# Moving five column operations of the quantization scales off VectorE in the last stage of a language-model tower

## Chip, cores and metric

One Trainium2 chip, one core. The metric is the device time of one execution in microseconds, the median of several runs.

## What is computed

A tower over 32 sequences of 128 tokens, width 256: a token MLP looked up by id, a causal attention block, a mixture of experts, a second attention with quantized keys and values, and last a gated MLP whose weights are ternary and whose activations are quantized to 8 bits per row. Only this last part is touched by the change:

```python
def _act_quant(x):
    scale = 127.0 / jnp.clip(jnp.max(jnp.abs(x), axis=-1, keepdims=True), 1e-05)
    xq = jnp.clip(jnp.round(x * scale), -128.0, 127.0) / scale
...
def _bitlinear(x, w):
    return jnp.einsum('bsi,oi->bso', _act_quant(x), _weight_quant(w))
gate = jax.nn.silu(_bitlinear(x, w_gate))
up = _bitlinear(x, w_up)
return _bitlinear(gate * up, w_down)
...
h = h + _L1_ffn_ref(_layernorm(h, axis=-1), ...)
```

## The kernel before

Every engine has its own program, written out by hand, and they meet by counting semaphores. `seen(engine, semaphore, i, ...)` makes an engine wait until the i-th use has been counted. There is no scheduler: the order on an engine is that of the code.

The last stage works on sequences s = 0 to 31 (128 rows on the partitions, 256 columns) and, for the normalization and the first quantization, on pairs of sequences q = 0 to 15. A loop over s is skewed: each engine does in step s the parts of several sequences.

- VectorE, step s: the product `fp` = Silu(gate) x up of s (L1617) and its largest magnitude `fmax`; the hidden scales `fpstep` and `fpinv`; then in odd steps the moments of a pair ahead (`fstats`, `fmv`, and the columns `fminus` and `fvar`, L1592 and L1593), in even steps the scales of a pair ahead (`ftop`, `fstep`, `finv`, and `fgate`, `fup`, `ffloor`, L1606 to L1610); last the add into `resid` of sequence s-2 (L1636).
- GpSimd, step s: the quantized hidden rows `fpq` and the column `fback` (L522, L524); in odd steps `frstd` and the normalized rows `fxn` (L501, L505), in even steps the quantized rows `fq` (L515).
- ScalarE, step s: Silu of s+1 into `ft` (L1175), the copy `fpT` (L1182), in odd steps the copy `fxT` (L1167).
- TensorE, step s: the rest of the gate and up products of s+1 (L943; the second half waits until product s is taken), the transposes of `fpq` (L954), in odd steps those of `fq` (L931), the down product of s-2 (L962).

The scales of pair q are made in step 2q-4. So pairs 0 and 1 have theirs before the first product, and the 14 pairs from 2 on in the even steps s = 0 to 26; the last moments are in step 25. Buffers are double or fourfold (`[:, q % 2]`, `[:, q % 4]`). Below, `fq(0)` or `finv(1)` is the instruction for pair 0 or 1.

Of the kernel before, what the change touches and what calls it, by code (L numbers as in the profile page):

```python
# [22 lines left out]
ALU = mybir.AluOpType  # L23
# [3 lines left out]
P = 128  # L27
# [6 lines left out]
EPS = 1e-5  # L34
# [5 lines left out]
def build(nc, x_t, codebook_t, tok_w1, tok_b1, tok_w2, tok_b2,  # L40
# [30 lines left out]
    with ExitStack() as ctx:  # L71
        def sb(name, shape, dt=F32, at=None):
            return (at or ctx).enter_context(nc.sbuf_tensor(name, shape, dt))

        def sem(name):
            return ctx.enter_context(nc.semaphore(name))
# [38 lines left out]
        wmean = sb("wmean", [P, 4])  # L115
        wscale = sb("wscale", [P, 4])
        winv = sb("winv", [P, 4])

        with ExitStack() as t_:
            cb = resid[:, 0:KD * ROWS // D].rearrange("p s d -> p (s d)").rearrange("p (k n) -> p k n", k=KD)  # L120
# [21 lines left out]
        with ExitStack() as m_:  # L142
# [6 lines left out]
            with ExitStack() as a_:  # L149
# [11 lines left out]
                with ExitStack() as a1_:  # L161
# [3 lines left out]
                    rstd = sb("rstd", [P, 2], at=a1_)  # L165
                    xn = sb("xn", [P, D], at=a1_)
# [34 lines left out]
        with ExitStack() as f_:  # L201
            fstats = sb("fstats", [P, 2, 6], at=f_)
            fmv = sb("fmv", [P, 2, 2, 2], at=f_)
            fvar = sb("fvar", [P, 2, 2], at=f_)
            fminus = sb("fminus", [P, 2, 2], at=f_)
# [5 lines left out]
            fstep = sb("fstep", [P, 4, 2], at=f_)  # L211
            finv = sb("finv", [P, 2, 2], at=f_)
            fgate = sb("fgate", [P, 4, 2], at=f_)
            fup = sb("fup", [P, 4, 2], at=f_)
            ffloor = sb("ffloor", [P, 4, 2], at=f_)
# [39 lines left out]
        F = {n: sem(f"f_{n}") for n in ("stats aggr var rstd xn chain scales q q_psum xT gate_psum up_psum silu prod pchain pinv"  # L255
                                        " pq back pq_psum pT down_psum resid").split()}
        stored = sem("out_stored")

        def seen(eng, s, i, k=1, per=1, n=SEQ):

            if not 0 <= i < n:
                return
            eng.wait_ge(s, i * per + k)

        def has(i, n=SEQ):
            return 0 <= i < n
# [97 lines left out]
        def _(pool):  # L364
# [125 lines left out]
            PAIRS = SEQ // 2  # L490

            def seen_pair(s, q):

                seen(pool, F[s], q, 1, 1, PAIRS)

            def ffn_center(q):
                if has(q, PAIRS):
                    b = q % 2
                    seen_pair("var", q)
                    seen_pair("q", q - 2)  # L500
                    pool.tensor_tensor(frstd[:, b, :], fvar[:, b, :], minus_half[:, 0:2], ALU.pow).then_inc(F["rstd"], 1)  # L501
                    seen_pair("rstd", q)
                    seen_pair("scales", q - 2)
                    for i in range(2):
                        ins = pool.tensor_scalar(fxn[:, b, i, :], resid[:, 2 * q + i, :], fminus[:, b, i:i + 1], frstd[:, b, i:i + 1],  # L505
                                                 ALU.add, ALU.mult)
                    ins.then_inc(F["xn"], 1)

            def ffn_quant(q):
                if has(q, PAIRS):  # L510
                    b = q % 2
                    seen_pair("scales", q)
                    seen_pair("q_psum", q - 2)
                    for i in range(2):
                        ins = pool.tensor_scalar(fq[:, b, i, :], fxn[:, b, i, :], finv[:, b, i:i + 1], ROUND, ALU.mult, ALU.add)  # L515
                    ins.then_inc(F["q"], 1)
# [10 lines left out]
            for s in range(-6, SEQ):  # L527
                ffn_quant_hidden(s)
                if s % 2:
                    ffn_center((s - 1) // 2 + 3)  # L530
                else:
                    ffn_quant(s // 2 + 2)
# [440 lines left out]
        def _(act):  # L973
# [183 lines left out]
            PAIRS = SEQ // 2  # L1157

            def seen_pair(s, q):

                seen(act, F[s], q, 1, 1, PAIRS)

            def fx_copy(q):
                if has(q, PAIRS):
                    seen_pair("q_psum", q)
                    seen(act, F["up_psum"], 2 * q - 3)
                    nc.scalar.activation(fxT[:, q % 2].rearrange("p i k n -> p (i k n)"), PS[:, 4, :], ACT.Identity, bias=minus_round[:, 0:1])\  # L1167
                      .then_inc(F["xT"], 1)

            def fsilu(s):  # L1170
                if has(s):
                    seen(act, F["gate_psum"], s)
                    seen_pair("scales", s // 2)
                    seen(act, F["prod"], s - 2)
                    nc.scalar.activation(ft[:, s % 2, :], PS[:, 0:2].rearrange("p a n -> p (a n)"), ACT.Silu,  # L1175
                                         scale=fgate[:, s // 2 % 4, s % 2:s % 2 + 1]).then_inc(F["silu"], 1)

            def fp_copy(s):
                if has(s):
                    seen(act, F["pq_psum"], s)  # L1180
                    seen(act, F["down_psum"], s - 2)
                    nc.scalar.activation(fpT[:, s % 2].rearrange("p k n -> p (k n)"), PS[:, 5:7].rearrange("p a n -> p (a n)"), ACT.Identity,  # L1182
                                         bias=minus_round[:, 0:1]).then_inc(F["pT"], 1)

            for s in range(-6, SEQ + 1):
                fsilu(s + 1)
                fp_copy(s - 1)
                if s % 2:
                    fx_copy((s - 1) // 2 + 2)

        @block.vector
        def _(dve):
            done = [0]

            def after_me(ins):

                done[0] += 1
                ins.then_inc(prep, 1)
                dve.wait_ge(prep, done[0])
# [52 lines left out]
            dve.wait_ge(prep_psum, 7)  # L1252
            after_me(dve.tensor_scalar(wmean[:], PS[:, 7, 0:4], 1.0 / (D * INNER), EPS, ALU.mult, ALU.max))
            after_me(dve.reciprocal(wscale[:], wmean[:]))
            after_me(dve.reciprocal(winv[:], wscale[:]))

            def ternary(dst, src, which):
# [316 lines left out]
            PAIRS = SEQ // 2  # L1574

            def seen_pair(s, q):

                seen(dve, F[s], q, 1, 1, PAIRS)

            def ffn_moments(q):  # L1580
                if has(q, PAIRS):
                    b = q % 2
                    for i in range(2):
                        dve.bn_stats(fstats[:, i, :], resid[:, 2 * q + i, :]).then_inc(F["stats"], 1)
                    for i in range(2):
                        seen(dve, F["stats"], 2 * q + i)
                        ins = dve.bn_aggr(fmv[:, b, i, :], fstats[:, i, :])
                    ins.then_inc(F["aggr"], 1)
                    seen_pair("aggr", q)
                    seen_pair("rstd", q - 2)  # L1590
                    seen_pair("xn", q - 2)
                    dve.tensor_scalar(fminus[:, b, :], fmv[:, b, :, 0], -1.0, None, ALU.mult)  # L1592
                    dve.tensor_scalar(fvar[:, b, :], fmv[:, b, :, 1], EPS, None, ALU.add).then_inc(F["var"], 1)  # L1593

            def ffn_scales(q):
                if has(q, PAIRS):
                    b, c = q % 2, q % 4
                    seen_pair("xn", q)
                    dve.tensor_reduce(ftop[:, b, :], fxn[:, b], AX.X, ALU.max, apply_absolute_value=True).then_inc(F["chain"], 1)
                    seen(dve, F["chain"], q, 1, 3)  # L1600
                    dve.tensor_scalar(fstep[:, c, :], ftop[:, b, :], EPS, 1.0 / 127.0, ALU.max, ALU.mult).then_inc(F["chain"], 1)
                    seen(dve, F["chain"], q, 2, 3)
                    seen_pair("q", q - 2)
                    dve.reciprocal(finv[:, b, :], fstep[:, c, :]).then_inc(F["chain"], 1)
                    seen(dve, F["silu"], 2 * q - 7)
                    dve.tensor_scalar(fgate[:, c, :], fstep[:, c, :], winv[:, 0:1], None, ALU.mult)  # L1606
                    seen(dve, F["back"], 2 * q - 7)
                    dve.tensor_scalar(fup[:, c, :], fstep[:, c, :], winv[:, 1:2], None, ALU.mult)
                    seen(dve, F["chain"], q, 3, 3)
                    dve.tensor_scalar(ffloor[:, c, :], finv[:, b, :], wscale[:, 1:2], EPS, ALU.mult, ALU.mult).then_inc(F["scales"], 1)  # L1610

            def ffn_prod(s):
                if has(s):
# [25 lines left out]
            for s in range(-6, SEQ + 2):  # L1639
                ffn_prod(s)  # L1640
                ffn_hidden_scales(s)
                if s % 2:
                    ffn_moments((s - 1) // 2 + 3)
                else:
                    ffn_scales(s // 2 + 2)
                ffn_add(s - 2)
# [74 lines left out]
```

## Time and profile before

| | us |
|---|---|
| median of 3 runs | 1356.52 (1356.49 to 1357.2) |
| profiled execution, its own time | 1357.17 |
| span of the profiled execution | 1355.1 |
| TensorE busy | 1219.3 (90%) |
| VectorE busy | 845.4 (62%) |
| ScalarE busy | 631.3 (47%) |
| GpSimd busy | 405.3 (30%) |

The span goes from the first to the last instruction. The busy times are over the whole program; the last stage begins at about 1181 us.

### The profile page before, as it was taken

The page shows a single profiled execution, that of the slowest core. Times are in us where ns is not written, and L with a number is a line of the kernel's source. Part 1 is how long each engine was busy: PE and PEld are TensorE (multiplying, and loading weights), DVE is VectorE, ACT ScalarE, POOL GpSimd, SP SyncE. Part 2 cuts the span into 40 slices and gives each one's busy share as a digit, 9 for nine tenths or more (in the row PEclk, how much of TensorE's full clock was granted, in tenths as well). Part 3 has the DMA queues.
Part 4 walks back from the last instruction along what each step waited for, and adds up shares of the span by engine and source line. Part 5 has one row for each costly group of instructions (what it writes and reads, how often), then busy time and mean ns, then how long its engine had stood idle before and what let it go on. Part 6 is the DMA issues. An engine that isn't in the chain of part 4 may idle for free.

```text
span 1355.1 us, 25546 instructions
## 1 busy us (share of the span) xinstructions
PE 1219.3 (90%) x9554; PEld 857.3 (63%) x9554; DVE 845.4 (62%) x1593; ACT 631.3 (47%) x1148; POOL 405.3 (30%) x535
## 2 busy tenths in 40 slices
PE   7999947999998999998999999589999999677776
PEld 4566635777776456665666666368888888545554
DVE  1532106899996563433333433369999998589996
ACT  2222216888886211111333333147777777545544
POOL 1010022333320047600000000446666553155553
PEclk9899979999999999999999999779999999989999
DMA  7332169533330012200222222211111110000001
GB/s 250 103 139 79 74 234 387 197 100 99 99 93 3 1 59 105 86 1 15 79 90 90 86 86 89 67 32 33 29 29 33 33 33 2 1 12 29 24 28 35
DMA packets 64054, 103.82 MB, mean 77 GB/s; under 512 B 9088, under 2 KB 47664, under 8 KB 63424
## 3 DMA queue, kind: packets, MB, share of 16 engines
q1 hardware_dynamic: 50528, 58.14, 12.8%
q0 software_dynamic: 13408, 44.05, 10.2%
q8 instruction: 80, 1.31, 0.4%
q14 instruction: 38, 0.31, 0.1%
HBM read 60.22 MB, written 41.94 MB: 75 GB/s over the span
## 4 chain that ended last, share of the span: by engine, by line
PE 78%; DVE 9%; ACT 5%; DMA 3%; issue 3%; POOL 1%; POOLq 0%; SPq 0%; DVEq 0%; ACTq 0%
PE banks L892 9%; PE banks L831 8%; PE banks L728 7%; PE banks L902 5%; PE banks L736 5%; PE banks L560 4%; PE banks L770 4%; PE banks L757 4%; PE banks L569 4%; PE banks L847 4%; PE banks L686 4%; DVE fp L1617 3%; PE banks L745 2%; DMA record<-qkv_table,idx 2%; PE banks L586 2%
## 5 line engine op out<-in xcount | busy, mean ns | idle before, releaser
L1329 DVE TENSOR_REDUCE rmax<-banks 128x16 f32<-128x2048 f32 x64 | 146.6, 2291 | 68.2 <-PE banks L686 68.2
L448 POOL DMA_INDIRECT yrow<-placed_y,place x64 | 63.6, 993 | 310.4 <-DMA placed_y<-ey 294.6
L728 PE MATMUL banks<-ident,prob 128*128 128x128 f32 x1024 | 140.1, 281 | 15.9 <-ACT prob L1027 10.7
L1027 ACT COPY prob<-banks 128x512 f32<-128x512 f32 x256 | 137.9, 591 | 19.8 <-PE banks L728 19.4
L1336 DVE TENSOR_TENSOR prob<-banks,rmax 128x2048 f32<-128x2048 f32 x64 | 146.4, 2287 | 1.1
L892 PE MATMUL banks<-w_sb,exT 128*128 x288 | 138.2, 603 | 0.3 <-issue 0.3
L728 PEld LDWEIGHTS banks<-ident,prob 128*128 128x128 f32 x1024 | 112.6, 142 | 30.0 <-ACT prob L1027 17.8
L1054 ACT ACTIVATE prob<-prob 128x2048 f32<-128x2048 f32 x64 | 122.7, 1918 | 18.2 <-DVE prob L1336 18.2
L1552 DVE SCALAR_TENSOR_TENSOR eact<-etanh,banks 128x256 f32<-128x256 f32 x72 | 30.3, 421 | 136.4 <-ACT etanh L1143 136.4
L831 PE MATMUL banks<-mxT,w_sb 128*128 128x512 f32 x256 | 112.6, 593 | 0.8 <-ACT mxT L1102 0.8
L943 PE MATMUL banks<-wgu_q,fxT 128*128 128x512 bf16 x256 | 67.8, 390 | 34.5 <-DVE fp L1617 33.2
L831 PEld LDWEIGHTS banks<-mxT,w_sb 128*128 128x128 f32 x256 | 48.0, 190 | 55.0 <-issue 53.6
L484 POOL DMA_INDIRECT placed_x<-mxn,place x64 | 61.5, 961 | 65.3 <-DVE tile_expert L1507 46.1
L902 PEld LDWEIGHTS banks<-w_sb,ehT 128*128 128x128 f32 x288 | 54.6, 190 | 38.8 <-issue 35.0
L902 PE MATMUL banks<-w_sb,ehT 128*128 x288 | 74.1, 380 | 1.1 <-ACT ehT L1137 1.1
L407 POOL DMA_INDIRECT resid<-token_table,idx x32 | 30.7, 959 | 147.6 <-PE banks L757 117.4
L1114 ACT ACTIVATE tnh<-banks 128x512 f32<-128x512 f32 x32 | 19.1, 597 | 118.4 <-PE banks L831 118.4
L892 PEld LDWEIGHTS banks<-w_sb,exT 128*128 128x128 f32 x288 | 50.0, 194 | 36.3 <-issue 36.3
L686 PE MATMUL banks<-k_pair,qT 32*128 32x256 f32 x1024 | 72.8, 403 | 0.0
L1143 ACT ACTIVATE etanh<-banks 128x256 f32<-128x256 f32 x72 | 27.6, 383 | 96.2 <-PE banks L892 96.2
L433 POOL TENSOR_SCALAR k_pair<-kv,minus_z,half_s 128x256 f32<-128x256 f32 x64 | 38.4, 605 | 113.2 <-DVE kv L1355 113.2
L770 PE MATMUL banks<-wout,oT 128*128 128x256 f32 x256 | 69.1, 392 | 0.9 <-ACT oT L1021 0.9
(203 smaller groups left out, 2462.3 us busy)
## 6 DMA issues: line engine op xcount, KB each, us to landing
placed_x<-zeros SPq DMA_DIRECT2D x8, 1152.0 KB, 14.5
ex<-placed_x SPq DMA_DIRECT2D x72, 128.0 KB, 2.1
placed_y<-ey SPq DMA_DIRECT2D x72, 128.0 KB, 1.7
qkv_table<-trec SPq DMA_DIRECT2D x16, 512.0 KB, 2.6
w_sb<-in_w SPq DMA_DIRECT2D x10, 512.0 KB, 10.6
wst<-in_w_gu POOLq DMA_DIRECT2D x4, 1024.0 KB, 6.2
out<-resid SPq DMA_DIRECT2D x32, 128.0 KB, 1.7
w_sb<-in_w SPq DMA_DIRECT2D x10, 256.0 KB, 11.3
```

Of the source, the lines that this page charges most:

```text
L686: mm = pe.matmul(PS[:, n, kb * 2 * P:(kb + 1) * 2 * P], qT[rows, b, kb, :], k_pair[rows, b, kb].rearrange("p e k -> p (e k)"), start=False ...
L728: mm = pe.transpose(PS[:, 4 + r % 2, c * P:(c + 1) * P], prob[:, b, 4 * r + c, :], ident[:])
L736: mm = pe.matmul(PS[:, 6, n * P:(n + 1) * P], wqkv[layer][:, k, n * P:(n + 1) * P], xT[:, k, :], start=(k == 0), stop=(k == KD - 1))
L770: mm = pe.matmul(PS[:, 6 - layer, 0:D], oT[:, k, :], wout[layer][:, k, :], start=(k == 0), stop=(k == KD - 1))
L831: mm = pe.matmul(PS[:, 2 * h + u], w13_sb[:, E + e, k, u * INTER + h * P:u * INTER + (h + 1) * P], mxT[:, b, k, :], start=(k == 0), stop=( ...
L892: mm = pe.matmul(PS[:, b], exT[:, b, k, :], w13_sb[:, bass.ds(e, 1), k, :].rearrange("p a n -> p (a n)"), start=(k == 0), stop=(k == KD - 1))
L902: mm = pe.matmul(PS[:, 4 + b, 0:D], ehT[:, k, :], w2_sb[:, bass.ds(e, 1), k, :].rearrange("p a n -> p (a n)"), start=(k == 0), stop=(k == ...
L943: mm = pe.matmul(PS[:, n], fxT[:, s // 2 % 2, s % 2, k, :], wgu_q[:, k, n * 512:(n + 1) * 512], start=(k == 0), stop=(k == KD - 1))
L1027: nc.scalar.copy(prob[:, b, 4 * r:4 * r + 4, :].rearrange("p a n -> p (a n)"), PS[:, 4 + r % 2, :]).then_inc(a["pT"], 1)
L1054: nc.scalar.activation(v, v, ACT.Exp).then_inc(a["prob"], 1)
L1329: dve.tensor_reduce(rmax[:], sc, AX.X, ALU.max).then_inc(a["rmax"], 1)
L1336: dve.tensor_tensor(prob[:, b], sc, spread(rmax[:], P), ALU.subtract).then_inc(a["shifted"], 1)
```

## The change

In the last stage `fminus` and `fvar` go from VectorE to GpSimd, ahead of `frstd`; `fgate`, `fup` and `ffloor` go from VectorE to ScalarE, in a new step `fscales` behind the copy `fpT`. The waits go with them: GpSimd's `fq` waits for `finv` (third count of `chain`) and no longer for `ffloor`. A column `floor_scale` is made once in the preparation of the weights.

```diff
             def ffn_center(q):
                 if has(q, PAIRS):
                     b = q % 2
+                    seen_pair("aggr", q)
+                    seen_pair("q", q - 2)
+                    pool.tensor_scalar(fvar[:, b, :], fmv[:, b, :, 1], 1.0, EPS, ALU.mult, ALU.add)
+                    pool.tensor_scalar(fminus[:, b, :], fmv[:, b, :, 0], -1.0, 0.0, ALU.mult, ALU.add).then_inc(F["var"], 1)
                     seen_pair("var", q)
-                    seen_pair("q", q - 2)
                     pool.tensor_tensor(frstd[:, b, :], fvar[:, b, :], minus_half[:, 0:2], ALU.pow).then_inc(F["rstd"], 1)
                     seen_pair("rstd", q)
-                    seen_pair("scales", q - 2)
+                    seen(pool, F["chain"], q - 2, 3, 3, PAIRS)
...
             def ffn_quant(q):
-                    seen_pair("scales", q)
+                    seen(pool, F["chain"], q, 3, 3, PAIRS)
...
+            def fscales(q):
+                if has(q, PAIRS):
+                    c = q % 4
+                    seen(act, F["chain"], q, 3, 3, PAIRS)
+                    nc.scalar.mul(fgate[:, c, :], fstep[:, c, :], winv[:, 0:1])
+                    seen(act, F["back"], 2 * q - 7)
+                    nc.scalar.mul(fup[:, c, :], fstep[:, c, :], winv[:, 1:2])
+                    seen(act, F["pinv"], 2 * q - 7)
+                    nc.scalar.mul(ffloor[:, c, :], finv[:, q % 2, :], floor_scale[:, 0:1]).then_inc(F["scales"], 1)
...
                 fp_copy(s - 1)
                 if s % 2:
                     fx_copy((s - 1) // 2 + 2)
+                else:
+                    fscales(s // 2 + 2)
...
+            dve.tensor_scalar(floor_scale[:], wscale[:, 1:2], EPS, None, ALU.mult)
...
             def ffn_moments(q):
+                    seen_pair("var", q - 2)
...
                     ins.then_inc(F["aggr"], 1)
-                    seen_pair("aggr", q)
-                    seen_pair("rstd", q - 2)
-                    seen_pair("xn", q - 2)
-                    dve.tensor_scalar(fminus[:, b, :], fmv[:, b, :, 0], -1.0, None, ALU.mult)
-                    dve.tensor_scalar(fvar[:, b, :], fmv[:, b, :, 1], EPS, None, ALU.add).then_inc(F["var"], 1)
...
             def ffn_scales(q):
+                    seen_pair("scales", q - 4)
                     dve.tensor_scalar(fstep[:, c, :], ftop[:, b, :], EPS, 1.0 / 127.0, ALU.max, ALU.mult).then_inc(F["chain"], 1)
                     seen(dve, F["chain"], q, 2, 3)
                     seen_pair("q", q - 2)
+                    seen(dve, F["scales"], q - 2, 1, 1, PAIRS)
                     dve.reciprocal(finv[:, b, :], fstep[:, c, :]).then_inc(F["chain"], 1)
-                    seen(dve, F["silu"], 2 * q - 7)
-                    dve.tensor_scalar(fgate[:, c, :], fstep[:, c, :], winv[:, 0:1], None, ALU.mult)
-                    seen(dve, F["back"], 2 * q - 7)
-                    dve.tensor_scalar(fup[:, c, :], fstep[:, c, :], winv[:, 1:2], None, ALU.mult)
-                    seen(dve, F["chain"], q, 3, 3)
-                    dve.tensor_scalar(ffloor[:, c, :], finv[:, b, :], wscale[:, 1:2], EPS, ALU.mult, ALU.mult).then_inc(F["scales"], 1)
```

On ScalarE, at the start of the last stage, behind the last copy of the attention, the order was this (the waits of each instruction in brackets):

```order
L1167 ACTIVATE fxT<-banks,minus_round 128x512 [waits f_q_psum,a1_resid]
L1175 ACT_TABLE_LOAD [waits f_scales]
L1175 ACTIVATE ft<-banks,fgate 128x1024 [waits f_gate_psum]
L1167 ACTIVATE fxT<-banks,minus_round 128x512 [waits f_q_psum]
L1175 ACTIVATE ft<-banks,fgate 128x1024 [waits f_scales,f_gate_psum]
```

It is this now, at the same place:

```order
L1178 ACTIVATE fgate<-fstep,winv 128x2 [waits f_chain,a1_resid]
L1180 ACTIVATE fup<-fstep,winv 128x2
L1182 ACTIVATE ffloor<-finv,floor_scale 128x2
L1171 ACTIVATE fxT<-banks,minus_round 128x512 [waits f_q_psum]
L1178 ACTIVATE fgate<-fstep,winv 128x2 [waits f_chain]
L1180 ACTIVATE fup<-fstep,winv 128x2
L1182 ACTIVATE ffloor<-finv,floor_scale 128x2
L1189 ACT_TABLE_LOAD [waits f_scales]
L1189 ACTIVATE ft<-banks,fgate 128x1024 [waits f_gate_psum]
L1171 ACTIVATE fxT<-banks,minus_round 128x512 [waits f_q_psum]
```

The table load for the first Silu has moved behind the three multiplications of pair 1, which wait for `finv` of pair 1.

On VectorE, in the loop, an even step from `ftop` on and the odd step after it were this:

```order
L1599 TENSOR_REDUCE ftop<-fxn 128x2 [waits f_xn]
L1601 TENSOR_SCALAR fstep<-ftop 128x2 [waits f_chain]
L1604 RECIPROCAL finv<-fstep 128x2 [waits f_q,f_chain]
L1606 TENSOR_SCALAR fgate<-fstep,winv 128x2 [waits f_silu]
L1608 TENSOR_SCALAR fup<-fstep,winv 128x2 [waits f_back]
L1610 TENSOR_SCALAR ffloor<-finv,wscale 128x2 [waits f_chain]
L1636 SCALAR_TENSOR_TENSOR resid<-banks,fback,resid 128x256 [waits f_back,f_down_psum]
L1617 TENSOR_TENSOR fp<-ft,banks 128x1024 [waits f_pq,f_up_psum,f_silu]
L1619 TENSOR_REDUCE fmax<-fp 128x1 [waits f_prod]
```

They are this now:

```order
L1612 TENSOR_REDUCE ftop<-fxn 128x2 [waits f_xn]
L1615 TENSOR_SCALAR fstep<-ftop 128x2 [waits f_scales,f_chain]
L1619 RECIPROCAL finv<-fstep 128x2 [waits f_scales,f_q,f_chain]
L1645 SCALAR_TENSOR_TENSOR resid<-banks,fback,resid 128x256 [waits f_back,f_down_psum]
L1626 TENSOR_TENSOR fp<-ft,banks 128x1024 [waits f_pq,f_up_psum,f_silu]
```

The add into `resid` has moved up to stand right behind `finv`.

On GpSimd, in the loop, an odd step and the start of the even one were this:

```order
L522 TENSOR_SCALAR fpq<-fp,fpinv 128x1024 [waits f_pq_psum,f_pinv]
L524 TENSOR_SCALAR fback<-fpstep,fup,winv 128x1 [waits f_resid]
L501 TENSOR_TENSOR frstd<-fvar,minus_half 128x2 [waits f_q,f_var]
L505 TENSOR_SCALAR fxn<-resid,fminus,frstd 128x256 [waits f_scales,f_rstd]
L505 TENSOR_SCALAR fxn<-resid,fminus,frstd 128x256
```

They are this now:

```order
L526 TENSOR_SCALAR fpq<-fp,fpinv 128x1024 [waits f_pq_psum,f_pinv]
L528 TENSOR_SCALAR fback<-fpstep,fup,winv 128x1 [waits f_resid]
L502 TENSOR_SCALAR fvar<-fmv 128x2 [waits f_q,f_aggr]
L503 TENSOR_SCALAR fminus<-fmv 128x2
L505 TENSOR_TENSOR frstd<-fvar,minus_half 128x2 [waits f_var]
L509 TENSOR_SCALAR fxn<-resid,fminus,frstd 128x256 [waits f_chain,f_rstd]
L509 TENSOR_SCALAR fxn<-resid,fminus,frstd 128x256
```

Two instructions stand ahead of `frstd`, and `frstd` waits for a count that GpSimd itself makes.

## Rows read from the trace of the kernel before

**Rows 1.** Chain that ended last, one pair: start us, us, engine, tile, line.

```profile
1216.13 0.18 DVE ffloor L1610
...
1217.89 1.04 PE banks L943 x4
```

**Rows 2.** Timeline, even step: start us, us, instruction, [idle before, releaser].

```profile
1211.59 1.21 DVE L1617 TENSOR_TENSOR fp<-ft,banks 128x1024 f32<-128x1024 f32 x1
...
1214.09 0.21 DVE L1627 TENSOR_SCALAR fpstep<-fmax,ffloor 128x1 f32<-128x1 f32 x1
...
1214.60 1.11 POOL L522 TENSOR_SCALAR fpq<-fp,fpinv 128x1024 f32<-128x1024 f32 x1 [1.64 <-DVE fpinv L1630]
...
1215.12 0.62 DVE L1601 TENSOR_SCALAR fstep<-ftop 128x2 f32<-128x2 f32 x1
...
1215.77 0.17 DVE L1604 RECIPROCAL finv<-fstep 128x2 f32<-128x2 f32 x1
...
1216.23 0.48 DVE L1636 SCALAR_TENSOR_TENSOR resid<-banks,fback,resid 128x256 f32<-128x256 f32 x1
```

**Rows 3.** Timeline, the odd step after it and the start of the next.

```profile
1216.62 1.21 DVE L1617 TENSOR_TENSOR fp<-ft,banks 128x1024 f32<-128x1024 f32 x1
...
1221.15 0.48 DVE L1636 SCALAR_TENSOR_TENSOR resid<-banks,fback,resid 128x256 f32<-128x256 f32 x1 [0.32 <-PE banks L962]
1221.55 1.21 DVE L1617 TENSOR_TENSOR fp<-ft,banks 128x1024 f32<-128x1024 f32 x1
...
1221.85 1.08 POOL L505 TENSOR_SCALAR fxn<-resid,fminus,frstd 128x256 f32<-128x256 f32 x2
```

**Rows 4.** Timeline near the end of the loop, VectorE.

```profile
1331.12 1.21 DVE L1617 TENSOR_TENSOR fp<-ft,banks 128x1024 f32<-128x1024 f32 x1
...
1335.61 1.21 DVE L1617 TENSOR_TENSOR fp<-ft,banks 128x1024 f32<-128x1024 f32 x1
...
1347.34 0.16 DVE L1630 RECIPROCAL fpinv<-fpstep 128x1 f32<-128x1 f32 x1
1347.42 0.48 DVE L1636 SCALAR_TENSOR_TENSOR resid<-banks,fback,resid 128x256 f32<-128x256 f32 x1
```

**Rows 5.** Timeline, start of the last stage.

```profile
1181.98 0.30 DVE L1587 BATCH_NORM_AGGREGATE fmv<-fstats 128x2 f32<-128x6 f32 x2
...
1182.63 0.71 POOL L501 TENSOR_TENSOR frstd<-fvar,minus_half 128x2 f32<-128x2 f32 x1 [19.38 <-DVE fvar L1593]
1183.45 1.09 POOL L505 TENSOR_SCALAR fxn<-resid,fminus,frstd 128x256 f32<-128x256 f32 x2
...
1185.30 0.17 DVE L1601 TENSOR_SCALAR fstep<-ftop 128x2 f32<-128x2 f32 x1
...
1186.15 0.93 POOL L515 TENSOR_SCALAR fq<-fxn,finv 128x256 f32<-128x256 f32 x2 [1.61 <-DVE ffloor L1610]
...
1187.28 0.70 POOL L501 TENSOR_TENSOR frstd<-fvar,minus_half 128x2 f32<-128x2 f32 x1 [0.20 <-DVE fvar L1593]
...
1189.11 1.28 ACT L1175 ACT_TABLE_LOAD   x1
...
1190.13 0.17 DVE L1604 RECIPROCAL finv<-fstep 128x2 f32<-128x2 f32 x1
...
1191.07 1.11 ACT L1175 ACTIVATE ft<-banks,fgate 128x1024 f32<-128x1024 f32 x1 [0.68 <-PE banks L943]
...
1192.85 1.22 DVE L1617 TENSOR_TENSOR fp<-ft,banks 128x1024 f32<-128x1024 f32 x1 [1.03 <-PE banks L943]
```

**Rows 6.** GpSimd's groups by form: count, busy us, mean ns, idle before.

```profile
L461 POOL TENSOR_TENSOR resid<-resid,bproj 128x256 f32<-128x256 f32 x32 | 30.5, 952 | 0.0
...
L501 POOL TENSOR_TENSOR frstd<-fvar,minus_half 128x2 f32<-128x2 f32 x16 | 11.3, 704 | 19.8 <-DVE fvar L1593 19.8
L524 POOL TENSOR_SCALAR fback<-fpstep,fup,winv 128x1 f32<-128x1 f32 x32 | 10.8, 337 | 0.0
```

**Rows 7.** Timeline, ScalarE in the second attention.

```profile
1125.69 0.62 ACT L1041 ACTIVATE qT<-banks,bq_scaled 128x128 f32<-128x128 f32 x2 [1.20 <-PE banks L736]
```

More of the change, by code:

```diff
@@ L117, in build @@
         winv = sb("winv", [P, 4])
+        floor_scale = sb("floor_scale", [P, 1])
         with ExitStack() as t_:
```

## The prediction

> **What bounds the kernel now.** The page first: TensorE is busy 90% of the span, VectorE 62%; an average over stages, so I go to the last stage, from 1181 us to the end, and read the chain that ended last in order of time. In one pair of steps [rows 1] it runs over VectorE's column operations, the add and the product of an even step, and from the end of that product through TensorE for the rest of the odd step. The two kinds of step have different limits. The timeline gives their lengths from product (`fp`) to product: 1211.59 to 1216.62 is 5.03 us for an even step (the one with `ffn_scales`), 1216.62 to 1221.55 is 4.93 us for an odd one (with `ffn_moments`) [rows 2, 3]. A pair is 9.96 us.
>
> In the even step nothing stands idle ahead of VectorE's add [rows 2]: VectorE is the limit. In the odd step the add has 0.32 us of idle time ahead of it, ended by TensorE's down product (L962) [rows 3]: there TensorE is the limit, and VectorE's work on moments is covered. So an operation taken from VectorE is worth its time in even steps and nothing in odd ones. How far the even step can shrink before TensorE stops it is seen near the end, where even steps have no scales left: 1331.12 to 1335.61 is 4.49 us [rows 4].
>
> **The even steps.** Removed from VectorE: `fgate`, `fup`, `ffloor`. The add then follows the reciprocal `finv`. `finv` starts at 1215.77, the add at 1216.23 [rows 2]; the same reciprocal form followed by the add starts it 0.08 us later (1347.34 to 1347.42) [rows 4]. Saved: 1216.23 - (1215.77 + 0.08) = 0.38 us. The new step is 5.03 - 0.38 = 4.65 us, above the floor of 4.49, so all of it counts. The waits added ahead of `fstep` and `finv` are on `scales` of four and two pairs ago, work that is then two steps old or more: nothing. There are 16 pairs; two scale operations lie before the first product, 14 in even steps of the loop. 14 x 0.38 = 5.32 us.
>
> One thing does not shrink. `fstep` takes 0.62 us for two columns here; it ends at 1215.74, and GpSimd's `fpq` that began at 1214.60 ends at 1215.71 [rows 2]. At the start of the stage, with GpSimd idle, the same `fstep` takes 0.17 us [rows 5]. So `fstep` is held until GpSimd's instruction is over, and that stays in the path of 4.65. The Trainium skill's page "SBUF — State Buffer", section "Who interferes with whom", says that VectorE's `tensor_scalar` in a two-port mode and a GpSimd instruction take one port pair in turns, each for its whole instruction. By that rule the trace agrees, and it speaks against part of this change: more and later GpSimd work can hold VectorE up. That is priced below.
>
> **The odd steps.** Removed from VectorE: `fminus` and `fvar`. Cover: the wait for TensorE at the add. Gain nothing; the wait grows from 0.32 us. The two go to GpSimd ahead of `frstd`, and `fxn` behind them is later. No row shows such an operation on GpSimd. Two `fxn`, each with two column operands, take 1.08 us [rows 3], two `fq` of the same size with one operand 0.93 [rows 5], so an operand is about 75 ns; `fback`, a single column with two of them, is 337 ns [rows 6], so with none about 337 - 150 = 187 ns. The nearest row being `fback`, of the same kind and size, I take this corrected value, rounded to 0.20 us each, and its uncorrected 0.34 as the upper value. `frstd` also waits for GpSimd's own result, some 0.1 us as between `frstd` and `fxn` (1182.63 + 0.71 = 1183.34 to 1183.45) [rows 5]. `fxn` started at 1221.85 and ran 1.08 us [rows 3]; 0.5 us later it ends at 1223.43, and at 0.34 each at 1223.71. Next on VectorE that could meet it is `fpstep`, 2.50 us after the product (1211.59 to 1214.09) [rows 2], so 1221.55 + 2.50 = 1224.05. Free by 0.6 or 0.3 us, and `ftop`, which needs `fxn`, starts later still. Cost: nothing.
>
> **ScalarE.** Three multiplications of two columns in each even step, behind `fpT` and ahead of the next Silu. Nearest row: two scaled activations of 128 columns end 0.62 us after the first starts [rows 7]; three small ones I put at 0.6 us together, at most three halves of that row, 0.93. They start when `finv` is done, about 1216.0, and delay the Silu from about 1216.5 to 1216.6 or 1217.0. Its result is next used by the product a whole step later. Cover: over 2 us. In ScalarE's new order no further table load stands in the loop. The one column operation added to VectorE's preparation of the weights costs some 0.1 us once, like the small ones here, ahead of stages in which TensorE is the busy engine; I leave it out.
>
> **The start of the stage.** This is not covered. In ScalarE's order, `fscales(1)` now stands ahead of the table load for Silu. Before, that load ran at 1189.11, long before the first Silu at 1191.07 [rows 5]. After it must wait for `finv(1)`. First pair: the aggregate ends at 1182.28; `fvar`, `fminus` and the own wait put `frstd` at 1182.36 + 0.40 + 0.11 = 1182.87, 0.24 later than 1182.63. `fq(0)` no longer waits for `ffloor`, 0.38 earlier: 1186.15 + 0.24 - 0.38 = 1186.01. GpSimd is free at 1186.94, then again two columns and a wait: `frstd(1)` at 1187.45, 0.17 later than 1187.28. `finv(1)` at 1190.13 + 0.17 = 1190.30, done at 1190.47; multiplications to 1191.15; table load 1.28 us to 1192.43; Silu 1.11 us to 1193.56; product at about 1193.62 instead of 1192.85 [rows 5]. Cost 0.77 us. With 0.34 us an operation the same sum gives 1.45; with free operations about 0.4.
>
> The page "ScalarE: Activation LUTs", section "What ACT_TABLE_LOAD costs", of the Trainium skill adds 1.38 us of drain to the 1.28 us of a load. The trace shows the load ending at 1190.39 and the Silu at work 0.68 us later, at 1191.07 [rows 5], so no full drain behind it; by the page the product would be 1.38 us later and the time 1353.4 (rival 3).
>
> **Sum.** 5.32 - 0.77 = 4.55 us. The profiled execution took 1357.17 us (span 1355.1 and 2.1 around it), 0.65 over the median of 1356.52; it would be 1352.6, and against the median the time is 1352.0 us.
>
> **Rivals.**
> 1. GpSimd becomes the limit (slower). Place: `fxn` in the odd step's tail, holding `fpstep` on VectorE and then `fpq`. It begins to matter where the moved operations cost over 0.50 us each, and outweighs the gain at about 0.65. At `frstd`'s 704 ns [rows 6] `fpstep` ends 0.22 us late in 13 steps (2.9 us; those behind the first), the start costs 2.75 and the first full pair 0.7: about 1357.5. At 952 ns, GpSimd's dearest elementwise row here [rows 6], 0.72 x 13 + 3.9 + 1.2 against 5.3: 1365. For: two-column `frstd` is dear. Against: it is a power; `fback` is of the kind moved. Slower 0.07; between 1353.8 and 1359, 0.06.
> 2. The change gives nothing: the add in the even step finds another wait that ends where the old one did (a multiplication on ScalarE that VectorE's `finv` or GpSimd needs). Then only the start is paid: 1357.3. Against: all such waits look two steps back. 0.05.
> 3. The start is dearer by another 1.4 us, because the load, the multiplications and the Silu do not follow each other closely, or because the second pair's chain is later than I have it (1.45 us with dear GpSimd operations): 1353.4. For: nearly all of this chain is in series with nothing beside it. Against: the rows leave 0.68 us at most behind a load. Chance 0.10.
>
> **How the numbers follow.** A measurement tells about 0.2% from no change, 2.7 us, so faster means below 1353.8. Forecast 0.72, rival 3 0.10, and 0.01 of the rest: faster 0.83. Same 0.10 (rival 2 and the middle of rival 1). Slower 0.07. The range: at the low end free GpSimd operations (5.32 - 0.4) and up to 0.8 us for the first odd step, which has no add and may shrink too: 1350.8. At the high end 0.34 us an operation and the 1.4 us of rival 3: 1356.52 - 5.32 + 1.45 + 1.38 = 1354.0. Outside it: 0.18.
>
> **What would show it.** In the profile after: even steps of 4.65 us and odd ones of 4.93; idle time ahead of the odd add near 1.0 us, and still none ahead of the even one; `fstep` still 0.62 us; `fvar` and `fminus` on GpSimd near 0.2 us; `fpstep` still 0.21 us; the table load starting near 1191.15 and the first product near 1193.6. The prediction is wrong if `fpstep` or `ftop` waits for `fxn` in every pair, if the odd step moves away from 4.93, or if the product of the odd step waits for anything but VectorE.

## The result and the profile after

The changed kernel takes 1354.14 us, the median of 10 runs (1352.0 to 1356.94), beside 1356.86 us for the kernel before in the runs made with it (10 runs, 1355.55 to 1359.04). The ratio is 0.9976 with a 95% interval of 0.9966 to 0.9986: 0.24% faster, some 3.3 us (the two medians themselves lie 2.7 us apart). In terms of the 1356.52 us of the prediction that is 1353.3. A repeat gave 0.9979 (0.9969 to 0.9989). The way was forecast. The range of 1350.8 to 1354.0 holds 1353.3, near its high end; the median as it stands, 1354.14, lies just above it. Of the 4.55 us expected about seven tenths came.

The loop did what was computed. In the timeline of the changed kernel, one pair (here and below a line gives start in us, duration in us, engine, line and instruction, and in brackets the idle time before it and what ended that):

```profile
1210.50 1.21 DVE L1626 TENSOR_TENSOR fp<-ft,banks 128x1024 f32<-128x1024 f32 x1
...
1211.46 1.09 POOL L509 TENSOR_SCALAR fxn<-resid,fminus,frstd 128x256 f32<-128x256 f32 x2
...
1213.00 0.21 DVE L1636 TENSOR_SCALAR fpstep<-fmax,ffloor 128x1 f32<-128x1 f32 x1
...
1213.51 1.11 POOL L526 TENSOR_SCALAR fpq<-fp,fpinv 128x1024 f32<-128x1024 f32 x1 [0.96 <-DVE fpinv L1639]
...
1214.03 0.62 DVE L1615 TENSOR_SCALAR fstep<-ftop 128x2 f32<-128x2 f32 x1
...
1214.68 0.17 DVE L1619 RECIPROCAL finv<-fstep 128x2 f32<-128x2 f32 x1
1214.76 0.48 DVE L1645 SCALAR_TENSOR_TENSOR resid<-banks,fback,resid 128x256 f32<-128x256 f32 x1
1214.88 0.30 ACT L1178 ACTIVATE fgate<-fstep,winv 128x2 f32<-128x2 f32 x1
...
1215.16 1.21 DVE L1626 TENSOR_TENSOR fp<-ft,banks 128x1024 f32<-128x1024 f32 x1
...
1219.69 0.48 DVE L1645 SCALAR_TENSOR_TENSOR resid<-banks,fback,resid 128x256 f32<-128x256 f32 x1 [0.75 <-PE banks L966]
1219.69 0.19 POOL L502 TENSOR_SCALAR fvar<-fmv 128x2 f32<-128x2 f32 x1
...
1220.09 1.21 DVE L1626 TENSOR_TENSOR fp<-ft,banks 128x1024 f32<-128x1024 f32 x1
```

Against [rows 2, 3]: the add starts 0.08 us after `finv`, the even step is 1215.16 - 1210.50 = 4.66 us, the odd one 4.93. VectorE's idle time ahead of the odd add went from 0.32 to 0.75 us: the 0.43 us that came free on VectorE there became waiting. `fstep` still takes 0.62 us and ends with `fpq`.

The start of the stage, against [rows 5]:

```profile
1180.89 0.30 DVE L1605 BATCH_NORM_AGGREGATE fmv<-fstats 128x2 f32<-128x6 f32 x2
1181.28 0.19 POOL L502 TENSOR_SCALAR fvar<-fmv 128x2 f32<-128x2 f32 x1 [19.11 <-DVE fmv L1605]
...
1189.35 0.17 DVE L1619 RECIPROCAL finv<-fstep 128x2 f32<-128x2 f32 x1
...
1189.94 0.28 ACT L1182 ACTIVATE ffloor<-finv,floor_scale 128x2 f32<-128x2 f32 x1
...
1190.24 1.28 ACT L1189 ACT_TABLE_LOAD   x1
...
1191.54 1.11 ACT L1189 ACTIVATE ft<-banks,fgate 128x1024 f32<-128x1024 f32 x1
...
1192.68 1.22 DVE L1626 TENSOR_TENSOR fp<-ft,banks 128x1024 f32<-128x1024 f32 x1 [2.30 <-ACT ft L1189]
```

The first product is 11.79 us after the first aggregate; before it was 1192.85 - 1181.98 = 10.87. Its wait is now ended by ScalarE's Silu. The Silu stands 0.02 us behind the table load, and the load 0.02 us behind the last of the three multiplications.

The surprise is in the tail, the steps from product 27 on, and there at the very end. TensorE's last rows, after:

```profile
1343.22 1.09 PE L958 MATMUL banks<-ident,fpq 128*128 128x128 f32 x8 [2.26 <-POOL fpq L526]
...
1344.15 1.55 PE L966 MATMUL banks<-wdn_q,fpT 128*128 128x256 bf16 x8
...
1346.37 1.78 PE L966 MATMUL banks<-wdn_q,fpT 128*128 128x256 bf16 x8 [0.67 <-DVE resid L1645]
```

and before:

```profile
1348.77 1.09 PE L954 MATMUL banks<-ident,fpq 128*128 128x128 f32 x8 [2.26 <-POOL fpq L522]
...
1349.70 1.04 PE L962 MATMUL banks<-wdn_q,fpT 128*128 128x256 bf16 x8
...
1351.41 1.03 PE L962 MATMUL banks<-wdn_q,fpT 128*128 128x256 bf16 x8 [0.67 <-DVE resid L1636]
```

The same two groups of eight matmuls take 1.55 and 1.78 us where they took 1.04 and 1.03. The busy time by stretches (after, 5 us from 1344 on; then before, from 1348.5 on; the number after POOL's column is the granted clock) says why:

```profile
1344.00:1349.00 5.00, 3.48 (x19) 2.01 (x17) 0.97 (x2) 1.11 (x1) 0.00 (x0) 0.66 0.08 27
```

```profile
1348.50:1353.50 5.00, 3.00 (x24) 2.32 (x24) 0.97 (x2) 1.11 (x1) 0.54 (x2) 1.00 0.16 52
```

The granted clock is 0.66 of the upper level, a mean over time at 2.4 and at 1.2 GHz. The fall does not begin at the same instruction in every execution. In the second trace of the changed kernel the transposes are slow already, and the last eight matmuls are quick again:

```profile
1343.35 1.97 PE L958 MATMUL banks<-ident,fpq 128*128 128x128 f32 x8 [2.26 <-POOL fpq L526]
...
1345.11 1.79 PE L966 MATMUL banks<-wdn_q,fpT 128*128 128x256 bf16 x8
...
1347.57 1.03 PE L966 MATMUL banks<-wdn_q,fpT 128*128 128x256 bf16 x8 [0.67 <-DVE resid L1645]
```

In step 2 GpSimd is in the way. `fpq` starts at 1203.92, as `fxn` ends; behind `fpinv` that is 0.49 us where it is 0.26 in the loop, and `ftop` waits too:

```profile
1203.43 0.16 DVE L1639 RECIPROCAL fpinv<-fpstep 128x1 f32<-128x1 f32 x1
...
1203.97 0.69 DVE L1612 TENSOR_REDUCE ftop<-fxn 128x2 f32<-128x512 f32 x1 [0.38 <-POOL fxn L509]
```

Because whole runs scatter by some us, mostly ahead of this stage (the first aggregate itself starts between 1180.75 and 1182.92 us in three traces of the kernel before), the stage is measured in the traces. All times are us, between starts read from VectorE's timeline; the last column is from the first aggregate to the end of the last add.

| kernel | first aggregate to product 0 | product 0 to 3 | product 3 to 27 | product 27 to end | whole stage |
|---|---|---|---|---|---|
| before | 10.87 | 13.81 | 119.54 | 26.76 | 170.98 |
| before, second trace | 10.87 | 13.82 | 119.55 | 26.78 | 171.02 |
| before, third trace | 10.88 | 13.81 | 119.57 | 26.77 | 171.03 |
| after | 11.79 | 12.90 | 115.06 | 28.03 | 167.78 |
| after, second trace | 11.78 | 12.89 | 115.04 | 28.35 | 168.06 |
| after, third trace | 11.80 | 12.91 | 115.08 | 28.37 | 168.16 |
| only the scales moved | 11.08 | 13.06 | 115.05 | 28.11 | 167.30 |
| only the moments moved | 11.14 | 13.63 | 119.50 | 26.77 | 171.04 |
| early table load | 10.71 | 13.49 | 115.08 | 26.76 | 166.04 |
| four more GpSimd operations | 13.82 | 13.90 | 117.07 | 26.76 | 171.55 |
| scales first | 11.81 | 12.48 | 113.00 | 26.77 | 164.06 |
| early load and scales first | 10.70 | 12.47 | 113.04 | 28.41 | 164.62 |
| after, with tail filler | 11.79 | 12.90 | 115.07 | 26.77 | 166.53 |
| both, with both fillers | 10.44 | 12.47 | 113.00 | 26.77 | 162.68 |

Read across the first row of after: +0.92 at the start, -0.91 over the first three steps, -4.48 in twelve pairs, +1.27 in the tail, together -3.20 us. That is the measured 0.24%. From product 27 to product 31 every kernel of the table takes 18.40 or 18.41 us; the tails differ only behind the last product.

### The profile page after: what moved, and what is told of

Its sections match the earlier page's. It is cut to its first block, busy times and chain, and to the rows that moved or that the text cites. A ratio compares the mean times of both kernels' runs of the same rounds, so it can differ in the third digit from the quotient of the medians.

```text
span 1350.8 us, 25545 instructions
## 1 busy us (share of the span) xinstructions
PE 1218.2 (90%) x9554; PEld 855.5 (63%) x9554; DVE 834.3 (62%) x1514; ACT 640.5 (47%) x1196; POOL 411.9 (30%) x567
## 4 chain that ended last, share of the span: by engine, by line
PE 78%; DVE 8%; ACT 5%; DMA 3%; issue 3%; POOL 2%; POOLq 0%; SPq 0%; ACTq 0%
PE banks L896 9%; PE banks L835 8%; PE banks L732 7%; PE banks L906 5%; PE banks L740 5%; PE banks L564 4%; PE banks L774 4%; PE banks L761 4%; PE banks L573 4%; PE banks L851 4%; PE banks L690 4%; DVE fp L1626 3%; DMA record<-qkv_table,idx 2%; PE banks L749 2%; PE banks L590 2%
```

## The experiments

**The same kernels again.** The changed kernel a second time:

> The changed kernel once more, for a second trace. Theory (the steps of the loop are as computed, and the tail's loss of 1.3 us in the first trace, where TensorE's granted clock was low in the last 18 us, belongs to that execution): even steps 4.66 us, odd 4.93, first product 0.9 us later against the first aggregate than before; tail from the product of step 27 to the last add 26.8 us as before; 4.5 us faster than the kernel before. Rival (the tail is longer because of the change): the tail is 28 us again and the gain 3.2 us.

Ratio 0.9979 (0.9969 to 0.9989). The tail is slow again, 28.35 us. The theory that the loss belongs to one execution is refuted. The kernel before, a second time:

> The kernel before once more, for a second trace and as a measure of what the comparison tells: the same time, ratio 1.000 within 0.001; tail from the product of step 27 to the last add 26.8 us unless TensorE's granted clock falls there, in which case about 28 us.

Ratio to itself 1.0006 (0.9995 to 1.0016); tail 26.78 us. One more trace of each:

> A third trace of the changed kernel. Theory (the slow tail comes with where the end of this kernel falls, in most of its executions): from the product of step 27 to the last add 28.0 to 28.4 us again. Rival (chance of the execution): 26.8 us as in both traces of the kernel before. All else as in the two traces at hand: 11.8 us from the first aggregate to the first product, 115.0 us for steps 3 to 26.

> A third trace of the kernel before. Tail 26.8 us by the theory of place, 28 us possible if it is chance. Steps 3 to 26 119.5 us either way.

28.37 and 26.77 us. So three traces of three with a slow tail after, none of three before; single times 1355.37 and 1358.04 us. The expectation of place is taken up with the step that failed, below.

**Only the scales moved.** `fminus` and `fvar` are back on VectorE as before:

```diff
...
                     ins.then_inc(F["aggr"], 1)
+                    seen_pair("aggr", q)
+                    seen_pair("rstd", q - 2)
+                    seen_pair("xn", q - 2)
+                    dve.tensor_scalar(fminus[:, b, :], fmv[:, b, :, 0], -1.0, None, ALU.mult)
+                    dve.tensor_scalar(fvar[:, b, :], fmv[:, b, :, 1], EPS, None, ALU.add).then_inc(F["var"], 1)
```

> Only fgate, fup and ffloor are moved to ScalarE; fminus and fvar stay on VectorE. Theory: the even steps carry the whole gain, so even steps 4.66 us, odd 4.93; the first product is late by the table load behind fscales(1) alone, 0.6 us or so; in all 4.5 us faster than before, within 0.5 us of the changed kernel. Rival (the moved moments also pay): at least 1 us slower than the changed kernel.

Ratio 0.9972 (0.9962 to 0.9982): the whole gain, not to be told from the 0.9976 of both parts. The twelve pairs take 115.05 us as with both parts; start and first three steps together 24.14 us, where the full change has 24.69 and the kernel before 24.68. The start costs 0.21 us instead of 0.92, less than the expected 0.6. Here `finv(1)` is earlier and the table load comes at 1191.69, 8.64 us after the first aggregate, where the full change has it after 9.35. Step 2 takes 4.66 us here and 4.91 with the full change.

**Only the moments moved:**

```diff
...
             def ffn_moments(q):
...
-                    seen_pair("aggr", q)
-                    seen_pair("rstd", q - 2)
-                    seen_pair("xn", q - 2)
-                    dve.tensor_scalar(fminus[:, b, :], fmv[:, b, :, 0], -1.0, None, ALU.mult)
-                    dve.tensor_scalar(fvar[:, b, :], fmv[:, b, :, 1], EPS, None, ALU.add).then_inc(F["var"], 1)
```

> Only fminus and fvar are moved to GpSimd; the three scale operations stay on VectorE. Theory: odd steps are limited by TensorE and stay 4.93 us, even steps stay 5.03; the pair's chain at the start is 0.2 us later; 1 us of either sign at most against before, so no change. Rival (VectorE's share of work is what counts): 16 pairs by 0.5 us, 4 us or more faster.

Ratio 1.0 (0.9991 to 1.001). The twelve pairs take 119.50 us against 119.54. Two operations fewer on VectorE in every odd step, 0.3 us ahead of a wait, bought nothing there. The first turns are an exception that cancels out: the first product is 0.27 us later than before, step 1, which has no add, falls from 4.13 to 3.72 us, and step 2 rises from 5.03 to 5.27. In the twelve pairs the two halves separate cleanly: all of the gain is in the even steps.

**The table load early.** One column of Silu ahead of all else in ScalarE's last stage:

```diff
...
             act.wait_ge(A[1]["resid"], SEQ)
+            nc.scalar.activation(silu_first[:, 0:1], minus_round[:, 0:1], ACT.Silu)
```

> The changed kernel with one Silu of a single column, whose result nothing reads, as ScalarE's first instruction of the last stage, so that the table is loaded while ScalarE waits for the first pair. Theory: the first product comes 1.2 us earlier than in the changed kernel (limited by TensorE's up product as before), nothing else moves; 1.2 us faster than the changed kernel, 5.7 faster than before. Rival (the first product is late by the chain on GpSimd, not by the load): under 0.3 us faster than the changed kernel.

Ratio 0.9970 (0.9959 to 0.9981). The first product comes at 10.71 instead of 11.79 us and waits for TensorE again:

```profile
1184.03 3.59 PE L948 MATMUL banks<-wgu_q,fxT 128*128 128x512 bf16 x8 [0.78 <-ACT fxT L1173]
...
1187.73 1.22 DVE L1628 TENSOR_TENSOR fp<-ft,banks 128x1024 f32<-128x1024 f32 x1 [1.20 <-PE banks L948]
```

That is even 0.16 us earlier than in the kernel before: with the load out of the chain the whole cost of the start is gone. (The moved moments feed that cost too: with the scales alone the load starts 0.71 us earlier and the start costs 0.21 us.) The theory had 1.2 us gained and nothing else moving. But 0.59 of the 1.08 us goes back in the next three steps (13.49 against 12.90), all of it in step 2. TensorE's rows there:

```profile
1193.28 1.04 PE L948 MATMUL banks<-wgu_q,fxT 128*128 128x512 bf16 x4 [1.98 <-DVE fp L1628]
...
1195.57 1.06 PE L936 MATMUL banks<-ident,fq 128*128 128x128 f32 x4
```

Four transposes take 1.06 us where four take 0.60 in the loop: TensorE's clock again, behind 1.98 us of idle time. (In the three traces of the changed kernel idle times of 2.02 to 2.09 us at the same place were followed by no fall.) The version below that has this load too keeps the 1.1 us. Net 0.5 us in this trace at the start, and no slow tail.

**GpSimd loaded further.** Four operations more, ahead of `fvar`:

```diff
...
+                    for n in range(4):
+                        pool.tensor_scalar(unused[:, n, :], fmv[:, b, :, 1], 1.0, EPS, ALU.mult, ALU.add)
                     pool.tensor_scalar(fvar[:, b, :], fmv[:, b, :, 1], 1.0, EPS, ALU.mult, ALU.add)
```

> The changed kernel with four more column operations on GpSimd ahead of fvar, whose results nothing reads: 4 x 0.26 = 1.04 us. fxn would then end 0.6 us after fpstep could start. Theory (VectorE's fpstep is held until GpSimd's instruction is over): fpstep ends about 0.4 us late, idle or stretched, and fpq with it; even steps about 5.1 us, 13 x 0.42 = 5.5 us slower than the changed kernel, so slower than the kernel before. Rival (only the semaphores count): fpq starts 0.1 us late, ftop 0.3 us late but hidden; even steps 4.75 us, about 1.5 us slower than the changed kernel.

Ratio 1.001 (0.9999 to 1.0021): the gain is gone, but not in the way of the theory. An even step of it:

```profile
1225.29 1.21 DVE L1629 TENSOR_TENSOR fp<-ft,banks 128x1024 f32<-128x1024 f32 x1
...
1227.26 1.09 POOL L512 TENSOR_SCALAR fxn<-resid,fminus,frstd 128x256 f32<-128x256 f32 x2
...
1227.79 0.21 DVE L1639 TENSOR_SCALAR fpstep<-fmax,ffloor 128x1 f32<-128x1 f32 x1
...
1228.33 1.11 POOL L529 TENSOR_SCALAR fpq<-fp,fpinv 128x1024 f32<-128x1024 f32 x1
1228.38 0.69 DVE L1615 TENSOR_REDUCE ftop<-fxn 128x2 f32<-128x512 f32 x1 [0.18 <-POOL fxn L512]
...
1229.10 0.36 DVE L1618 TENSOR_SCALAR fstep<-ftop 128x2 f32<-128x2 f32 x1
...
1229.98 1.21 DVE L1629 TENSOR_TENSOR fp<-ft,banks 128x1024 f32<-128x1024 f32 x1
```

`fpstep` runs its 0.21 us in the middle of `fxn`: it isn't held. The even step is 4.69 us; the 0.18 us that `ftop` waits is taken from `fstep`'s wait for `fpq`, and only `fpq`'s 0.03 us of delay is left. So the rival of semaphores alone is right about the loop. The loss is all at the beginning, where each extra operation is in series: first product at 13.82 us, then 13.90 for three steps. In the last of these, step 2, GpSimd is the limit: `fpq`, which stands behind `fxn` in GpSimd's order, starts 1.50 us after `fpinv`, where it is 0.26 in the loop, and the step takes 5.91 us. Step 3 takes 6.60 us instead of 4.93, with a stretch of low clock (1210 to 1215) behind 2.25 us of idle time on TensorE:

```profile
1210.00:1215.00 5.00, 4.64 (x24) 3.53 (x25) 2.77 (x8) 1.50 (x3) 2.50 (x8) 0.66 0.08 26
```

**Scales first.** In even steps `ffn_scales` stands ahead of `ffn_hidden_scales`:

```diff
                 ffn_prod(s)
+                if s % 2 == 0:
+                    ffn_scales(s // 2 + 2)
                 ffn_hidden_scales(s)
                 if s % 2:
                     ffn_moments((s - 1) // 2 + 3)
-                else:
-                    ffn_scales(s // 2 + 2)
```

> The changed kernel with ftop, fstep and finv of an even step ahead of fpstep and fpinv on VectorE, so that fstep runs while GpSimd has nothing to do. Theory (fstep's 0.62 us is the wait for GpSimd's fpq): fstep takes 0.17 us, the even step falls to TensorE's limit of 4.49 us, 13 x 0.17 = 2.2 us faster than the changed kernel. Rival (fstep takes 0.62 us because of ftop just ahead of it): fstep stays 0.62, even step 4.63, nothing gained.

Ratio 0.9956 (0.9942 to 0.9970), the trace's stage 3.7 to 4.1 us shorter than with the change alone. In an even step of it:

```profile
1214.51 0.17 DVE L1615 TENSOR_SCALAR fstep<-ftop 128x2 f32<-128x2 f32 x1
...
1215.34 1.12 POOL L526 TENSOR_SCALAR fpq<-fp,fpinv 128x1024 f32<-128x1024 f32 x1 [1.86 <-DVE fpinv L1639]
1215.51 0.48 DVE L1645 SCALAR_TENSOR_TENSOR resid<-banks,fback,resid 128x256 f32<-128x256 f32 x1 [0.27 <-PE banks L966]
```

With GpSimd idle `fstep` takes 0.17 us, and the add now waits for TensorE in the even step too: 4.49 us. `ftop` still stands just ahead of `fstep`, so the rival is out. This shows the reading of `fstep` in the prediction: the 0.45 us more that it took were the wait for `fpq`. Twelve pairs give 2.06 us, the first steps 0.4, and the tail is quick in this trace.

**Both together:**

> Both: the early Silu of a single column and the scales ahead of the hidden scales. Theory: the gains add, 1.2 + 2.2 = 3.4 us faster than the changed kernel, about 8 us faster than the kernel before. Rival: one of them hides the other, 2.2 us.

Ratio 0.9950 (0.9934 to 0.9966), 6.8 us where 8 were expected, and not to be told from the 0.9956 of scales first. In the trace the gains add up until the tail: 10.70 + 12.47 = 23.17 us for the start and three steps against 24.29 for scales first, 1.1 us better, and 113.04 for the pairs. Then a tail of 28.41 us takes 1.6 away, so that the stage is 164.62 us where scales first alone has 164.06.

**Filling TensorE's idle stretch.** In the tail TensorE waits 2.26 us for the last `fpq`. Eighteen transposes go there:

```diff
                 if has(s):
+                    if s == SEQ - 1:
+                        seen(pe, F["silu"], s)
+                        for k in range(18):
+                            pe.transpose(PS[:, 0, k % 4 * P:(k % 4 + 1) * P], ident[:], ident[:])
                     seen(pe, F["pq"], s)
```

> The changed kernel with 18 transposes of the identity on TensorE, whose results nothing reads, in its idle 2.3 us ahead of the last hidden transposes. Theory (TensorE's granted clock falls in the tail because of that idle stretch): tail 26.8 us in the trace, and 1 us faster than the changed kernel in the median. Rival (the fall has another cause, or the filler is in the way): tail again 28 us, or the last transposes start later.

Ratio 0.9962 (0.9949 to 0.9974), median 1352.61 us. This interval overlaps with that of the change alone, so what the filler is worth rests on the stage in the traces. The tail is 26.77 us, the stage 166.53, 1.2 to 1.6 us less than in the three traces without the filler. Its rows and its clock:

```profile
1343.56 2.13 PE L958 MATMUL banks<-ident 128*128 128x128 f32 x18
...
1345.98 1.09 PE L962 MATMUL banks<-ident,fpq 128*128 128x128 f32 x8 [0.29 <-POOL fpq L526]
1346.91 1.04 PE L970 MATMUL banks<-wdn_q,fpT 128*128 128x256 bf16 x8
```

```profile
1344.00:1350.00 6.00, 4.69 (x40) 3.77 (x38) 1.92 (x6) 1.11 (x1) 1.44 (x2) 1.00 0.13 45
```

**All of it,** with 24 more transposes at the start of the stage, where TensorE is idle for 6 us:

```diff
             pe.wait_ge(A[1]["resid"], SEQ)
+            for k in range(24):
+                pe.transpose(PS[:, 0, k % 4 * P:(k % 4 + 1) * P], ident[:], ident[:])
```

> Early Silu and scales ahead of the hidden scales, with the filler of the tail and 24 more such transposes at the start of the stage, where TensorE stands idle for 6 us. Theory: stage of 164.6 us in the trace of the version without fillers falls by 1.6 us (tail at 26.8) and by up to 1.5 us (the first eight matmuls of gate and up take 2.1 us at the full granted clock and not 3.6), to about 161.5; some 9.5 us faster than the kernel before. Rival: TensorE's clock is not what limits the first product, then only the tail's 1.6 us.

1349.03 us, ratio 0.9934 (0.9919 to 0.9949): the quickest version, 0.66% or about 9 us below the kernel before, where the change alone gives 0.24%. The stage is 162.68 us, not 161.5: the tail's filler did its part, that of the start only 0.26 us of the hoped 1.5. The granted clock was 1.00 while the transposes ran and 0.50 when the first product came:

```profile
1184.00:1187.00 3.00, 2.54 (x23) 2.55 (x24) 1.28 (x5) 0.26 (x2) 1.38 (x4) 1.00 0.02 5
1187.00:1192.00 5.00, 1.22 (x7) 0.71 (x7) 1.89 (x7) 1.35 (x4) 3.43 (x9) 0.83 0.00 0
1192.00:1196.00 4.00, 3.88 (x12) 1.95 (x12) 2.46 (x8) 1.67 (x4) 2.51 (x6) 0.50 0.00 0
```

The 24 transposes ended at 1187.3, and TensorE stood idle again for most of the next 5 us. Filler over the whole wait was not tried.

## Why the prediction was right, and where not

- **Which engine limits which step: right.** Shown by the two halves. The moments alone gave nothing; the scales alone gave 4.49 us in twelve pairs.
- **0.38 us in 14 even steps: right.** Measured 4.48 / 12 = 0.37 us a pair; even steps 4.66 us for the computed 4.65, odd ones 4.93.
- **`fstep` is held by GpSimd's `fpq`: right,** shown by moving it away (0.62 to 0.17 us).
- **The idle time ahead of the odd add: too high.** Near 1.0 us was forecast, 0.75 was measured. The two operations freed 0.43 us there, not the 0.68 that 1.0 would need. Nothing in the sum hangs on it.
- **GpSimd's column operations at 0.20 us: right,** 191 ns each. Between two of them stand 0.26 us, so a pair of them moved `frstd` by 0.27 us at the first aggregate, where 0.24 was computed.
- **ScalarE's three multiplications: right in sum.** 0.30, 0.28 and 0.28 us, overlapping, 0.7 us with the start of the load, hidden in the loop.
- **The start, 0.77 us: slightly low.** 0.92 in the trace, in three executions alike. The table load began 9.35 us after the first aggregate; computed were 9.17. Most of the difference is in `finv(1)`, which is 0.31 us later against the first aggregate than before and not 0.17. The Silu follows the load by 0.02 us. So of a drain behind the load (the Trainium skill's page "ScalarE: Activation LUTs", section "What ACT_TABLE_LOAD costs") the trace shows nothing here, and rival 3 did not come. The early load shows that the cost comes through the load: without it in the chain the first product is 0.16 us earlier than before. The two bounds do not come out of the sum as it stands: four operations in series at 0.34 us would give 0.77 + 4 x 0.14 = 1.33 us, not 1.45, and free ones about nothing, not 0.4.
- **The first three steps: 0.91 us gained** where the sum had 0.76 (steps 0 and 2). Step 1, which has no add, went from 4.13 to 3.72 us, as the lower end of the range allowed, and step 2 gave 0.26 us of it back: 4.91 us instead of 4.65, as `fxn` kept `fpq` back on GpSimd and `ftop` on VectorE. The 0.15 us gained here beyond the sum and the 0.15 us lost beyond it at the start cancel, which is luck.
- **The step that failed: that nothing else moves.** The sum took the rest of the stage as unchanged. The tail, in which no instruction of the five stands, grew by 1.27 to 1.60 us in each of the three traces, because TensorE's granted clock fell at its last transposes and matmuls. Without it the stage is 4.5 us shorter: 0.92 - 0.91 - 4.48 = -4.47, against -4.55 computed. With it, 2.9 to 3.2 us, as the ratio of 0.9976 says. The filler speaks for TensorE's idle 2.26 us as a condition of the fall: in both traces that have it the clock stayed at 1.00. What stays open is why the clock falls in this kernel and not in the one before, with the same tail. It fell in the changed kernel (three times), with the scales alone, and with both improvements; it did not fall with the moments alone, the early load, the extra GpSimd work or scales first, all with the same idle stretch. It is no matter of how long the stage is (the early load, at 139.28 us from first aggregate to product 27, had none, and the scales alone at 139.19 had it). What does separate these traces is where the stretch lies. Counted from the start of the span it begins between 1340.4 and 1343.4 us in the five traces with the fall, and at 1336.6, at 1339.8 or between 1345.3 and 1348.5 in the seven without. By this the loss would hang on where in time the end of the kernel falls, and not on anything that the change does to the tail. That is a correlation only: no run moved the tail of one kernel in time.
- **Rival 1 was priced on a wrong step.** It had `fpstep` held by `fxn` from 0.50 us an operation on. With 1.04 us added `fpstep` was not held; the loop lost 0.03 us a pair. Only its term for the first full pair has a counterpart: step 2, where `fxn` holds `fpq` back on GpSimd itself. Shared out over the two moved operations that is 0.72 us each (0.20 + 0.52), so the price at which GpSimd takes the gain away by the loop is above the 0.65 us given; by the start and the steps behind it the gain was gone.

## What to carry to other kernels

Before moving work off an engine, find for each repeating step which wait ends last: in this loop an operation ahead of a wait was worth nothing, and operations in the step without one were worth all the time that they took in it. Then walk the first and the last turn of the loop. A small instruction put into an engine's queue carries its wait to all behind it, here a table load; and a gain of the order of 1 us can be taken back by TensorE's clock in a stage that was not touched, so compare several traces stretch by stretch before an expected gain is called missing.

## What the runs showed of the hardware

- VectorE's `tensor_scalar` of two columns waited for GpSimd's instruction (0.62 us for 0.17), and one of a single column did not (0.21 us in the middle of `fxn`, with 1.04 us of work added to GpSimd). The Trainium skill's page "VectorE: DVE Perf Modes", section "Mode 2×_2P — use both read ports for one tensor", has each read port stream one half of the outermost dimension. The two rows fit that, if a single column is taken as one that can't be halved. It is not shown: the two instructions also differ in their operands (`fstep` has two constants, `fpstep` has a column).
- A GpSimd `tensor_scalar` of two columns with constants takes 191 ns, with two column operands of one column 337 ns.
- An idle stretch of 2.26 us on TensorE was followed by a granted clock of 0.66 over 5 us in one kernel and of 1.00 in another. Which it is repeated from execution to execution of the same kernel, three of three each. Stretches of 2.25 and 1.98 us inside the loop (with more GpSimd work, with the early load) were followed by such a fall too, each costing a step some 0.6 us or more; stretches of 2.10 us (with more GpSimd work) and of 2.02 to 2.09 (in the changed kernel) were not. So in these traces the length of the stretch alone does not tell.
